# Causal attention in a fused decoder: scores a second time with keys as rows, the maximum folded into the product

## Chip, cores and metric

One core of one Trainium2 chip. The metric is the device time of one execution of the whole program, in microseconds (us); the kernel before was run three times, and its median is compared.

## The reference

The program is a decoder of two layers over 4 sequences of 256 tokens with 256 features, in float32. The change touches one part of it, the self-attention of layer 1 (its code is not repeated in full; it is the usual one):

- `q, k, v` are three products of the normalised tokens with `w_project` (768 x 256), split into 16 heads of 16 features;
- scores are `q k^T / 4`, later keys are masked out for each query (causal), a softmax is taken over the keys;
- the heads' outputs `softmax x v` go side by side through `w_out` (256 x 256) and are added to the tokens.

Ahead of it come a gated linear recurrence, a token-dependent expert choice with the context matrices and a ternary linear layer; behind it grouped-query attention with fp8-rounded inputs and a mixture of experts.

## The kernel before

Three stages follow one another, each ended by a barrier of all engines: `front_stage` (up to the rounded inputs of the second attention), `group_attention_stage` and, twice, `mixed_experts_stage`. Only `front_stage` is touched. Each engine's program is written out by hand, in order; engines meet at semaphores. PSUM banks are handed out by `Fills`: `plan_front` names every fill of each of the 8 banks in order, and TensorE's `claim` of a fill waits until the fill before it in that bank has been drained. What TensorE finished is awaited with `wait_full`, what was drained with `wait_drained`.

The tokens are cut in two halves `h` of 512 tokens (2 sequences). The attention runs in 16 steps (`STEPS`); step i is one half h, one sequence s, one of two blocks j of 128 feature rows and one parity e, and handles 4 heads (`HG`): in a block of 128 rows there are 8 heads of 16 rows, and the queries `qT` are kept once for each parity, with the rows of the other parity zeroed, so that a product over 32 rows yields one head. `kT` is kept once.

The loop of TensorE (from `for i in range(STEPS + 3)` in `_(pe)`) does in pass i:

- `score(i + 1, pair)`, twice: for two heads, four products of 32 rows (128 queries x 128 keys and 128 x 256 keys for the later queries; L590), then four masks of 128x128 added by a product of the identity with `causal16` (L593, L594). Each head fills one of banks 0 to 3 (a ring).
- `turn_probs(i - 1)`: 12 turns of 128x128 into banks 4 to 6 (L608).
- `average(i - 2)`: eight products, values as the stationary operand of 32 columns, 256 and 128 columns of turned probabilities streaming (L623, L627), into bank 7, drained once in two steps.
- what is inserted: for the second half `heads_in(1, what)` with what = x, q, k, v at the end of passes 2 to 5 (`C_SPLIT`; L438, L575, L553), `heads_out(0)` (the output projection of the first half, L553) at the end of pass 10 (`OUT_STEP`), the turn of the tokens for the next stage at pass 13 (`QUANT_STEP`, L438), `heads_out(1)` at pass 18.

VectorE takes the negated row maxima of each pair from PSUM (`row_max`, L1015), the reciprocals of the sums (`invert`, L1022), copies two of three banks of turned probabilities (`take_probs`, L1029) and, every second pass, the heads' outputs (`take_heads`, L1035); between these stand `take_keys(1)` (L1008), `mixing` at pass 6, the addition of the projection (`add`, L880), the norms Q1 and Q2 of the first half at passes 11 and 12 (statistics L850, root on GpSimd L1165, L858) and four times `quantise` (L1041 to L1046) from pass 15 on. ScalarE computes the exponentials with the maximum as a bias and the sum as a by-product (`exps`, L757) and copies one bank of turned probabilities (`take_probs`, L765), and takes the inserted queries and values. GpSimd multiplies the probabilities by the reciprocals (`scale_probs`, L1188), takes the roots and the last step of the quantising (`split`, L1194). All tiles of the stage lie in `c.work`, so that their names in the profile are `work`.

Of the kernel before, what the change touches and what calls it, by code (L numbers as in the profile page):

```python
# [27 lines left out]
ALU = mybir.AluOpType  # L28
# [173 lines left out]
class Fills:  # L202
# [4 lines left out]
    def __init__(self, sem, banks):  # L207
        self.full = [sem(f"full{b}") for b in range(banks)]
        self.drained = [sem(f"drained{b}") for b in range(banks)]
        self.place, self.had = {}, [0] * banks  # L210

    def plan(self, bank, name):
        self.place[name] = (bank, self.had[bank])
        self.had[bank] += 1

    def claim(self, pe, name):

        bank, before = self.place[name]
        if before:
            pe.wait_ge(self.drained[bank], before)  # L220
        return bank
# [28 lines left out]
OUT_STEP, QUANT_STEP = 10, 13  # L250
# [3 lines left out]
def plan_front(f):  # L254
# [49 lines left out]
    ring, at = list(range(4)), 0  # L304
    take(*[("S", 0, n) for n in range(HG)])
    for n, name in enumerate((("xT", "T", 1, 0), ("xT", "T", 1, 1), ("Yt", 1, 0), ("Yt", 1, 1))):
        f.plan(4 + n, name)
    for i in range(STEPS + 3):
        if i + 1 < STEPS:
            take(*[("S", i + 1, n) for n in range(HG)])  # L310
        if 0 <= i - 1 < STEPS:
            for m in range(3):
                f.plan(4 + m, ("P", i - 1, m))
        if 0 <= i - 2 < STEPS and i % 2 == 0:
            f.plan(7, ("O", (i - 2) // 2))
        for h in range(2):
            if h == 1 and i in C_SPLIT:
                what = C_SPLIT[i]
                take(*[("xT", "C", 1, k) if what == "x" else (what, 1, k) for k in range(2)])
            if i == OUT_STEP + NG * h:  # L320
                take(("Yc", h, 0), ("Yc", h, 1))
            if h == 0 and i == QUANT_STEP:
                take(("xT", "Q", 0, 0), ("xT", "Q", 0, 1))
    take(("xT", "Q", 1, 0), ("xT", "Q", 1, 1))


def front_stage(nc, c, a):

    with Stage(nc) as st:
# [19 lines left out]
        lowered, inverted, scaled = st.sem("lowered"), st.sem("inverted"), st.sem("scaled")  # L349
# [20 lines left out]
        probs = [c.work[:, s:s + 3, :].rearrange("p a n -> p (a n)").rearrange("p (h n) -> p h n", h=HG) for s in (36, 39, 12)]  # L370
        pT = [c.work[:, s:s + 3, :] for s in (30, 33)]
# [27 lines left out]
        T_COLS = (slice(0, P), slice(P, P + S))  # L399

        with nc.Block() as block:
# [29 lines left out]
            def _(pe):  # L431
# [147 lines left out]
                def score(i, pair):  # L579
# [5 lines left out]
                    heads = (2 * pair, 2 * pair + 1)  # L585
                    banks = [fills.claim(pe, ("S", i, n)) for n in heads]
                    for t in range(2):
                        for n, bank in zip(heads, banks):
                            rows = slice(32 * n, 32 * n + 32)
                            pe.matmul(c.ps[:, bank, T_COLS[t]], qT[h][rows, 2 * j + e, s * S + t * P:s * S + (t + 1) * P],  # L590
                                      kT[h][rows, j, s * S:s * S + (t + 1) * P], start=t == 0, stop=False, skip_group_check=True)
                    for n, bank in zip(heads, banks):
                        pe.matmul(c.ps[:, bank, 0:P], c.ident16[:], c.causal16[:], start=False, stop=True, skip_group_check=True)  # L593
                        last = pe.matmul(c.ps[:, bank, 2 * P:3 * P], c.ident16[:], c.causal16[:], start=False, stop=True,  # L594
                                         skip_group_check=True)
                        fills.filled(last, ("S", i, n))

                def turn_probs(i):
                    ring = probs[i % 3]
                    for m in range(3):  # L600
                        pe.wait_ge(scaled, 4 * i + (2 * m + 2 if m < 2 else 4))
                        bank = fills.claim(pe, ("P", i, m))
                        for n in range(4):
                            if m < 2:
                                head, cols = 2 * m + n // 2, slice(n % 2 * P, n % 2 * P + P)
                            else:
                                head, cols = n, slice(2 * P, 3 * P)
                            last = pe.transpose(c.ps[:, bank, n * P:(n + 1) * P], ring[:, head, cols], c.ident[:])  # L608
                        fills.filled(last, ("P", i, m))

                def average(i):
# [6 lines left out]
                    for m in range(3):  # L618
                        fills.wait_drained(pe, ("P", i, m))
                    turned_ = pT[i % 2]  # L620
                    for n in range(HG):
                        cols = slice(j * P + 32 * n, j * P + 32 * n + 32)
                        pe.matmul(c.ps[32 * n:32 * n + 32, bank, 0:S], v_tok[h][:, e, 2 * s, cols],  # L623
                                  turned_[:, n // 2, n % 2 * S:(n % 2 + 1) * S], start=e == 0, stop=False, skip_group_check=True)
                    for n in range(HG):
                        cols = slice(j * P + 32 * n, j * P + 32 * n + 32)
                        last = pe.matmul(c.ps[32 * n:32 * n + 32, bank, P:S], v_tok[h][:, e, 2 * s + 1, cols],  # L627
                                         turned_[:, 2, n * P:(n + 1) * P], start=False, stop=e == 1, skip_group_check=True)
                    if e == 1:
                        fills.filled(last, name)  # L630

# [33 lines left out]
                for i in range(STEPS + 3):  # L665
# [18 lines left out]
            def _(act):  # L684
# [50 lines left out]

                def take_values(h):
# [12 lines left out]
                def exps(i, pair):  # L749
                    act.wait_ge(lowered, 4 * i + 2 * pair + 2)  # L750
                    if i >= 3 and pair == 0:
                        fills.wait_full(act, ("P", i - 3, 2))
                    for n in (2 * pair, 2 * pair + 1):
                        bank = fills.bank(("S", i, n))
                        for t in range(2):
                            at = 4 * pair + 2 * t + n % 2
                            last = act.activation(probs[i % 3][:, n, T_COLS[t]], c.ps[:, bank, T_COLS[t]], ACT.Exp,  # L757
                                                  bias=c.neg_max[:, i % 3, at:at + 1],
                                                  accum_out=c.row_sum[:, i % 3, at:at + 1])
                        fills.drain(last, ("S", i, n))  # L760

                def take_probs(i):
                    name = ("P", i, 0)
# [1276 lines left out]
```

## Time and profile before

| | us |
|---|---|
| three runs | 1126.52, 1126.57, 1121.99 (median 1126.52) |
| the profiled execution | 1118.19 |
| its span | 1116.6 |
| TensorE busy in the span | 963.2 (86%) |
| VectorE busy | 695.8 (62%) |
| ScalarE busy | 606.6 (54%) |
| GpSimd busy | 179.7 (16%) |

Times are microseconds from the span's start. PE is TensorE's matmul, PEld its load of the stationary operand, DVE VectorE, ACT ScalarE, POOL GpSimd. L590 is line 590 of the kernel before. A float32 product shows as two records, so that four products are x8. PEclk is the clock granted to TensorE as a share of 2.4 GHz. In a timeline each row has start, time until the last end, engine, line, what is written and read, the count, and in brackets how long the engine sat idle before it and what ended that.

### The profile page before, as it was taken

What the parts mean: (1) busy time and instruction counts of PE and PEld (TensorE: products, weight loads), DVE (VectorE), ACT (ScalarE), POOL (GpSimd) and SP (SyncE); (2) the same over time, 40 slices, a digit from 0 to 9 for tenths busy, and PEclk for the clock granted to TensorE, in tenths of its full rate; (3) what the DMA queues carried; (4) which work ended last, traced back from release to release, by engine and by line L of the source; (5) the groups of instructions that cost most, each with busy time, mean ns of one, the idle gap of its engine ahead of it and who ended that gap; (6) DMA issues with size and microseconds to landing.
All of it is one profiled execution on the core that took longest, in us unless ns stands there. A gap on an engine that the chain in (4) does not pass through costs nothing. (4 is left out here: it accounts for less than half of the span.)

```text
span 1116.6 us, 16174 instructions
## 1 busy us (share of the span) xinstructions
PE 963.2 (86%) x5510; PEld 737.8 (66%) x5510; DVE 695.8 (62%) x1600; ACT 606.6 (54%) x2294; POOL 179.7 (16%) x187
## 2 busy tenths in 40 slices
PE   6989987887605699999999999999999999759597
PEld 3656655565404678888887888788888787544354
DVE  4555535466862367677676767676767676646554
ACT  4342325554522486767676767677776766413131
POOL 2000214343530110101101010101010101000000
PEclk9999997998857799999999999999999999869889
DMA  6000000000005110010010100100100000000000
GB/s 194 1 1 1 1 0 1 1 1 1 1 0 168 58 58 1 1 57 1 1 57 2 50 8 1 58 1 1 58 1 1 1 1 1 1 1 0 19 0 19
DMA packets 23121, 23.21 MB, mean 21 GB/s; under 512 B 3009, under 2 KB 22018, under 8 KB 23042
## 3 DMA queue, kind: packets, MB, share of 16 engines
q1 hardware_dynamic: 22944, 22.17, 6.2%
q8 instruction: 44, 0.72, 0.3%
q14 instruction: 35, 0.29, 0.1%
q10 hardware_dynamic: 98, 0.03, 0.0%
HBM read 21.15 MB, written 1.05 MB: 20 GB/s over the span
## 5 line engine op out<-in xcount | busy, mean ns | idle before, releaser
L1562 ACT ACTIVATE probs<-ps,score_bias 128x256 f32<-128x256 f32 x256 | 117.4, 484 | 112.7 <-DVE score_bias L1639 112.7
L1393 PE MATMUL ps<-w_hi,xq 128*128 128x256 f32 (+1 forms) x512 | 131.4, 297 | 7.0 <-DVE heads L1624 5.2
L1393 PE MATMUL ps<-w_lo,xq 128*128 128x256 f32 (+1 forms) x512 | 122.2, 281 | 0.0
L1449 PE MATMUL ps<-kT,qT 128*128 128x256 f32 x512 | 118.5, 385 | 3.2 <-ACT qT L1530 3.2
L1624 DVE TENSOR_TENSOR heads<-ps,head_rstd 128x384 f32<-128x384 f32 x128 | 62.4, 550 | 92.5 <-POOL head_rstd L1685 92.5
L1438 PE MATMUL ps<-probsT,values 128*128 128x512 f32 x256 | 117.1, 601 | 0.8 <-issue 0.8
L1449 PEld LDWEIGHTS ps<-kT,qT 128*128 128x128 f32 x512 | 97.0, 194 | 16.3 <-issue 3.9
L1517 ACT ACTIVATE squares<-ps 128x128 f32<-128x128 f32 x384 | 106.5, 323 | 0.7
L1393 PEld LDWEIGHTS ps<-w_hi,xq 128*128 128x128 f32 x512 | 99.1, 194 | 8.4 <-DVE heads L1624 5.6
L1639 DVE TENSOR_REDUCE score_bias<-ps 128x2 f32<-128x512 f32 x128 | 88.5, 692 | 23.4 <-PE ps L1449 23.4
L1393 PEld LDWEIGHTS ps<-w_lo,xq 128*128 128x128 f32 x512 | 99.0, 193 | 0.8
L1517 ACT ACTIVATION_READ_ACCUMULATOR squares<-ps 128x1 f32 x384 | 93.6, 255 | 0.0
L1684 POOL TENSOR_SCALAR head_sum<-head_sum 128x12 f32<-128x12 f32 x32 | 6.5, 202 | 527.6 <-ACT values L1519 527.6
L1414 PE MATMUL ps<-ident,probs 128*128 128x128 f32 x512 | 71.9, 282 | 18.3 <-DVE probs L1649 8.9
L1460 PE MATMUL ps<-wp_hi,cat 128*128 128x256 f32 x256 | 76.4, 335 | 4.0 <-DVE cat L199 4.0
L1438 PEld LDWEIGHTS ps<-probsT,values 128*128 128x128 f32 x256 | 46.9, 193 | 48.2 <-issue 48.2
L1414 PEld LDWEIGHTS ps<-ident,probs 128*128 128x128 f32 x512 | 57.4, 143 | 29.4 <-DVE probs L1649 22.7
L1649 DVE TENSOR_SCALAR probs<-probs,score_inv 128x256 f32<-128x256 f32 x256 | 73.0, 349 | 2.3
L1685 POOL TENSOR_TENSOR head_rstd<-head_sum,minus_half 128x12 f32<-128x12 f32 x32 | 72.6, 2269 | 2.7
L1550 ACT ACTIVATE cat_y<-ps,vec_inv 128x256 bf16<-128x256 f32 x128 | 57.0, 525 | 25.5 <-PE ps L1438 24.8
L1403 PE MATMUL ps<-w_x,ctxT 128*128 128x256 f32 x256 | 67.4, 387 | 0.0
L1460 PE MATMUL ps<-wp_lo,cat 128*128 128x256 f32 x256 | 63.8, 286 | 0.0
(242 smaller groups left out, 1998.0 us busy)
## 6 DMA issues: line engine op xcount, KB each, us to landing
raw_p<-in_L_xattn_wproj_dram SPq DMA_DIRECT2D x16, 256.0 KB, 3.7
raw_w<-in_L_xattn_wq_dram SPq DMA_DIRECT2D x8, 256.0 KB, 2.8
raw_w<-in_L_xattn_wqx_dram SPq DMA_DIRECT2D x8, 256.0 KB, 3.1
raw_w<-in_L_xattn_w_kv_x_dram SPq DMA_DIRECT2D x16, 128.0 KB, 3.4
x_all<-in_x_dram SPq DMA_DIRECT2D x2, 512.0 KB, 6.5
work<-in_ctx_dram SPq DMA_DIRECT2D x1, 1024.0 KB, 8.7
raw_w<-in_L_xattn_wk_dram SPq DMA_DIRECT2D x8, 128.0 KB, 3.0
raw_w<-in_L_xattn_wv_dram SPq DMA_DIRECT2D x8, 128.0 KB, 3.4
```

Of the source, the lines that this page charges most:

```text
L1393: last = pe.matmul(c.ps[:, bank, at:at + width], x, w[:, par, k, col:col + width], start=k == 0 and m == 0, stop=k == KD - 1 and m == 1)
L1403: last = pe.matmul(c.ps[:, bank, 256:512], c.ctxT[:, b, k, t * P:(t + 1) * P], c.w_x[:, par, k, :], start=k == 0, stop=k == KD - 1)
L1414: last = pe.transpose(c.ps[:, bank, i * P:(i + 1) * P], c.probs[:, side, i // 2, i % 2, kt * P:(kt + 1) * P], c.ident[:])
L1438: last = pe.matmul(c.ps[:, bank, :], c.values[:, o.seq_of_average, kt, side, :], c.probsT[:, 2 * side + kt, :], start=kt == 0, stop=kt == 1)
L1449: last = pe.matmul(c.ps[:, bank, t * S:(t + 1) * S], c.qT[:, side, h, t * P:(t + 1) * P], c.kT[:, side, :], start=True, stop=True)
L1460: last = pe.matmul(c.ps[:, bank, t * D:(t + 1) * D], c.cat[:, i, t * P:(t + 1) * P], w[:, par, i, :], start=i == 0 and m == 0, stop=i == 3 ...
L1517: act.activation(c.squares[:, t, 3 * i + h, :], c.ps[:, bank, h * HD:(h + 1) * HD], ACT.Square, accum_out=c.head_sum[:, t, 3 * i + h:3 * i ...
L1562: last = act.activation(c.probs[:, side, h, t, :], c.ps[:, ring.bank(j), t * S:(t + 1) * S], ACT.Exp, bias=c.score_bias[:, i:i + 1], accum ...
L1624: proj.drain(v.tensor_tensor(c.heads[:, o.par, t, 3 * i:3 * i + 3, :], c.ps[:, proj.bank(2 * t + i), 0:3 * HD].rearrange("p (h n) -> p h n ...
L1639: v.tensor_reduce(c.score_bias[:, i:i + 2], c.ps[:, bank, :].rearrange("p (t n) -> p t n", n=S), AX.X, ALU.max, negate=True).then_inc(bias ...
L1649: ins = v.tensor_scalar(p, p, c.score_inv[:, 4 * side + i:4 * side + i + 1], None, ALU.mult)
L1685: pool.tensor_tensor(rstd, total, c.minus_half[:], ALU.pow).then_inc(rstd_ready, 1)
```

## The change

The probabilities are no longer turned. Scores are computed twice. The first set serves only for the row maxima, which VectorE writes, negated, into a zeroed tile `best` at the column of a feature row that the head doesn't use (the other parity's). Two turns of `best` on TensorE give 128x256 of PSUM that hold the negated maxima in those rows; VectorE adds them to the queries (`lift`). The keys are now kept once per parity, with a row of ones at the matching place (`take_keys`, now on ScalarE), so that the second product, with keys as rows and queries as columns, is score minus maximum. Its exponential (128x384 in one operation per head) is the turned probability, not normalised. The average gets eight more products with a tile of ones (`ones32`), which yield the sums in the same rows as the outputs, and `take_heads` takes their reciprocal (128x256) and multiplies. `invert`, `scale_probs`, `turn_probs` and `take_probs` go.

Banks 0 to 5 are used in three pairs, in turn by the first and the second scores and by what is inserted; bank 6 holds the turned maxima, bank 7 outputs and sums. The loop has 18 passes instead of 19; the average follows one pass after the scores instead of two; the projection of the first half is put in pass 9 and the tokens' turn in pass 12 instead of 10 and 13.

```diff
-OUT_STEP, QUANT_STEP = 10, 13
+OUT_STEP, QUANT_STEP = 9, 12
...
+    def plan_pair(self, bank, name):
+        self.place[name] = (bank, self.had[bank])
+        self.beside[name] = (bank + 1, self.had[bank + 1])
+        self.had[bank] += 1
+        self.owed[bank + 1] = (bank, self.had[bank])
...
+    def next_pair():
+        nonlocal at
+        at += 1
+        return (0, 2, 4)[(at - 1) % 3]
...
+    for i in range(STEPS + 2):
         if i + 1 < STEPS:
-            take(*[("S", i + 1, n) for n in range(HG)])
+            for pair in range(2):
+                f.plan_pair(next_pair(), ("S", i + 1, pair))
+        if i < STEPS:
+            for pair in range(2):
+                f.plan_pair(next_pair(), ("ST", i, pair))
...
-        kT = [c.work[:, b + 4:b + 6, :] for b in base]
+        kT = [c.work[:, b + 12:b + 16, :] for b in base]
...
+                def turn_best(i):
+                    for pair in range(2):
+                        fills.wait_drained(pe, ("S", i, pair))
+                    name = ("T", i)
+                    bank = fills.claim(pe, name)
+                    for t in range(2):
+                        last = pe.transpose(c.ps[:, bank, t * P:(t + 1) * P], best[i % 2][:, t, :], c.ident[:])
+                    fills.filled(last, name)
+
+                def score_turned(i, pair):
+                    h, s, j, e = group(i)
+                    fills.wait_drained(pe, ("T", i))
+                    name = ("ST", i, pair)
+                    first = fills.claim(pe, name)
+                    for t in range(2):
+                        for n in range(2):
+                            rows = slice(64 * pair + 32 * n, 64 * pair + 32 * n + 32)
+                            pe.matmul(c.ps[:, first + n, T_COLS[t]], kT[h][rows, 2 * j + e, s * S + t * P:s * S + (t + 1) * P],
+                                      lifted[i % 2][rows, t * P:S], start=t == 0, stop=False, skip_group_check=True)
+                    for n in range(2):
+                        for at in (0, S):
+                            last = pe.matmul(c.ps[:, first + n, at:at + P], c.causal16[:], c.ident16[:], start=False, stop=True,
+                                             skip_group_check=True)
+                    fills.filled(last, name)
...
+                    for t in range(2):
+                        for total in range(2):
+                            for n in range(HG):
+                                cols = slice(j * P + 32 * n, j * P + 32 * n + 32)
+                                weights = c.ones32[:, e, :] if total else v_tok[h][:, e, 2 * s + t, cols]
+                                last = pe.matmul(c.ps[32 * n:32 * n + 32, bank, total * S + t * P:(total + 1) * S], weights,
+                                                 pT[i % 2][:, n, T_COLS[t]], ...)
...
                     if i + 1 < STEPS:
                         score(i + 1, 0)
                         score(i + 1, 1)
+                    if i < STEPS:
+                        score_turned(i, 0)
+                        score_turned(i, 1)
                     if 0 <= i - 1 < STEPS:
-                        turn_probs(i - 1)
-                    if 0 <= i - 2 < STEPS:
-                        average(i - 2)
+                        average(i - 1)
+                    if i + 1 < STEPS:
+                        turn_best(i + 1)
...
+                    for n in range(2):
+                        last = act.activation(pT[i % 2][:, 2 * pair + n, :], c.ps[:, first + n, 0:S + P], ACT.Exp)
+                    fills.drain(last, ("ST", i, pair))
...
                     bank = fills.wait_full(v, name)
-                    fills.drain(v.tensor_copy(oT[h][:, j, s * S:(s + 1) * S], c.ps[:, bank, 0:S]), name)
+                    order.link(v.reciprocal(c.row_inv[:], c.ps[:, bank, S:2 * S]))
+                    fills.drain(v.tensor_tensor(oT[h][:, j, s * S:(s + 1) * S], c.ps[:, bank, 0:S], c.row_inv[:], ALU.mult), name)
...
+                for i in range(STEPS + 2):
                     if i + 1 < STEPS:
                         row_max(i + 1, 0)
+                        row_max(i + 1, 1)
+                        lift(i + 1)
+                    if 0 <= i - 1 < STEPS and i % 2 == 0:
+                        take_heads(i - 1)
+                    if i == OUT_STEP:
                         add("Yc", 0)
+                    if i == 7:
                         mixing()
                     if i == OUT_STEP + 1:
                         layernorm("Q1", 0, x[0], xn[0], None)
                     if i == OUT_STEP + 2:
                         layernorm("Q2", 0, xn[0], twice[0], normed[0])
-                    if 0 <= i - QUANT_STEP - 2 < len(KINDS):
-                        quantise(0, i - QUANT_STEP - 2)
+                    if 0 <= i - QUANT_STEP - 1 < len(KINDS):
+                        quantise(0, i - QUANT_STEP - 1)
```

On ScalarE `exps(i, pair)` also waits that the average of step i - 2 has read its buffer, and what is inserted in pass i is taken in the same pass instead of the next.

## Rows read from the trace of the kernel before

**Rows 1.** Busy time by stretch: length, PE, PEld, DVE, ACT, POOL busy, PEclk, DMA, GB/s.

```profile
171.82:297.45 125.63, 99.54 (x873) 69.19 (x873) 75.42 (x196) 67.83 (x274) 57.45 (x72) 0.87 0.01 1
178.00:187.00 9.00, 6.76 (x36) 5.00 (x36) 4.33 (x11) 4.90 (x23) 5.87 (x8) 0.51 0.00 1
```

**Rows 2.** Timeline, TensorE in passes 6 to 8.

```profile
224.61 0.92 PE L590 MATMUL ps<-work 32*128 32x128 f32 x8
...
225.47 0.10 PEld L593 LDWEIGHTS ps<-causal,ident 128*128 128x128 bf16 x1 [0.33 <-issue]
...
225.80 0.92 PE L590 MATMUL ps<-work 32*128 32x128 f32 x8
...
226.89 1.48 PE L608 MATMUL ps<-ident,work 128*128 128x128 f32 x12
...
228.30 0.64 PE L623 MATMUL ps<-work 128*32 128x256 f32 x8
...
228.75 0.40 PE L627 MATMUL ps<-work 128*32 128x128 f32 x8
...
229.88 0.92 PE L590 MATMUL ps<-work 32*128 32x128 f32 x8 [0.73 <-ACT work L757]
...
235.58 0.92 PE L590 MATMUL ps<-work 32*128 32x128 f32 x8 [0.73 <-ACT work L757]
```

**Rows 3.** The same timeline, ScalarE: copy of 512 columns, sum read, exponential of 256.

```profile
227.53 0.60 ACT L765 ACTIVATE work<-ps 128x512 f32<-128x512 f32 x1 [2.15 <-PE ps L608]
...
228.28 0.20 ACT L757 ACTIVATION_READ_ACCUMULATOR work<-ps,neg_max 128x1 f32 x1
...
228.37 0.48 ACT L757 ACTIVATE work<-ps,neg_max 128x256 f32<-128x256 f32 x1
```

**Rows 4.** Timeline of TensorE alone, around what is inserted in passes 3 to 5.

```profile
199.87 0.40 PE L627 MATMUL ps<-work 128*32 128x128 f32 x8
200.21 3.70 PE L575 MATMUL ps<-xT,w_q1T 128*128 128x512 f32 x8
...
216.06 0.92 PE L590 MATMUL ps<-work 32*128 32x128 f32 x8 [2.53 <-DVE work L1008]
...
220.96 3.72 PE L553 MATMUL ps<-w_v1T,xT 128*128 128x256 f32 x16
```

**Rows 5.** Timeline, the norm ahead of the loop and the start of pass 1.

```profile
175.96 1.38 DVE L858 TENSOR_SCALAR xn<-x_all,half_mv,half_rstd 128x256 f32<-128x256 f32 x4 [1.43 <-POOL half_rstd L1165]
...
180.23 1.65 PE L590 MATMUL ps<-work 32*128 32x128 f32 x8 [5.98 <-ACT work L757]
```

**Rows 6.** Timeline, norm Q1, the maxima behind it, starts of passes 13 and 14.

```profile
265.16 1.40 DVE L850 BATCH_NORM_STATS2 half_stats<-x_all 128x6 f32<-128x256 f32 x4
...
268.38 1.38 DVE L858 TENSOR_SCALAR xn<-x_all,half_mv,half_rstd 128x256 f32<-128x256 f32 x4 [1.41 <-POOL half_rstd L1165]
...
269.90 1.00 DVE L1015 TENSOR_REDUCE neg_max<-ps 128x2 f32<-128x256 f32 x2
...
272.80 1.65 PE L590 MATMUL ps<-work 32*128 32x128 f32 x8 [3.31 <-ACT work L757]
...
282.11 0.92 PE L590 MATMUL ps<-work 32*128 32x128 f32 x8 [0.94 <-ACT work L757]
```

**Rows 7.** Groups by line and form, VectorE, 165 to 295: busy us, mean ns, idle before.

```profile
L1022 DVE RECIPROCAL row_inv<-row_sum 128x4 f32<-128x4 f32 x32 | 5.5, 171 | 3.7 <-ACT work L757 3.5
...
L1035 DVE COPY work<-ps 128x256 f32<-128x256 f32 x7 | 2.9, 416 | 1.6 <-PE ps L627 1.6
```

**Rows 8.** The users of one tile: count, duration in ns least/median/most, start, form.

```profile
L931 DVE RECIPROCAL vec_inv<-vec x1: 515/515/515, 35.6 to 35.6; 128x57 f32<-128x57 f32 x1
```

**Rows 9.** Timeline, end of the loop: last exit, projection of half two, its addition.

```profile
296.98 0.42 DVE L1035 COPY work<-ps 128x256 f32<-128x256 f32 x1
...
297.45 6.35 PE L553 MATMUL ps<-w_outT,work 128*128 128x256 f32 x16 [2.33 <-DVE work L1035]
...
304.89 1.41 DVE L880 TENSOR_TENSOR x_all<-x_all,ps 128x256 f32<-128x256 f32 x4
```

More of the change, by code:

```diff
@@ L220, in claim @@
             pe.wait_ge(self.drained[bank], before)
+        if self.beside[name]:
+            other, count = self.beside[name]
+            pe.wait_ge(self.drained[other], count)
         return bank
@@ L584, in score @@
                             fills.wait_drained(pe, ("k", h, n))
-                    heads = (2 * pair, 2 * pair + 1)
-                    banks = [fills.claim(pe, ("S", i, n)) for n in heads]
+                    name = ("S", i, pair)
+                    first = fills.claim(pe, name)
                     for t in range(2):
[L588 to L609, printed above, removed]
+                        for n in range(2):
+                            rows = slice(64 * pair + 32 * n, 64 * pair + 32 * n + 32)
+                            pe.matmul(c.ps[:, first + n, S_COLS[t]], qT[h][rows, 2 * j + e, s * S + t * P:s * S + (t + 1) * P],
+                                      kT[h][rows, 2 * j + e, s * S:s * S + (t + 1) * P], start=t == 0, stop=False,
+                                      skip_group_check=True)
@@ new lines, in score @@
+                    for n in range(2):
+                        for at in (0, 2 * P):
+                            last = pe.matmul(c.ps[:, first + n, at:at + P], c.ident16[:], c.causal16[:], start=False, stop=True,
+                                             skip_group_check=True)
+                    fills.filled(last, name)
+                def turn_best(i):
+                    for pair in range(2):
+                        fills.wait_drained(pe, ("S", i, pair))
[4 more added lines that the diff above has]
+                    fills.filled(last, name)
@@ L749, in exps @@
                 def exps(i, pair):
[L750 to L763, printed above, removed]
-                    bank = fills.wait_full(act, name)
-                    fills.drain(act.activation(pT[i % 2][:, 0, :], c.ps[:, bank, :], ACT.Copy), name)
+                    first = fills.wait_full(act, ("ST", i, pair))
+                    if i >= 2 and pair == 0:
+                        if i % 2:
+                            fills.wait_full(act, ("O", (i - 2) // 2))
+                        else:
+                            act.wait_ge(averaged, (i - 2) // 2 + 1)
+                    for n in range(2):
+                        last = act.activation(pT[i % 2][:, 2 * pair + n, :], c.ps[:, first + n, 0:S + P], ACT.Exp)
+                    fills.drain(last, ("ST", i, pair))
                 def take_affine(h):
@@ L826, in _ @@
                         exps(i, 1)
-                    what = C_SPLIT.get(i - 1)
+                    what = C_SPLIT.get(i)
                     if what == "x":
@@ L1031, in take_heads, with lift @@
+                def lift(i):
+                    h, s, j, e = group(i)
+                    name = ("T", i)
+                    bank = fills.wait_full(v, name)
+                    if i >= 2:
+                        fills.wait_full(v, ("ST", i - 2, 1))
+                    fills.drain(v.tensor_tensor(lifted[i % 2], qT[h][:, 2 * j + e, s * S:(s + 1) * S], c.ps[:, bank, 0:S], ALU.add),
+                                name)
                 def take_heads(i):
@@ L1147, in constants @@
                     pool.tensor_copy(c.ident16[:], c.ident[:])
+                    order.wait()
+                    for e in range(2):
+                        pool.memset(c.ones32[:, e, HD1 * e:HD1 * (e + 1)], 1.0)
                     order.link(pool.memset(c.causal[:], 0.0))
```

180 lines of the change are left out of this document (84 added, 96 removed).

## The prediction

> **What bounds the kernel now.** I read the engine busy times of the changed stretch first, then TensorE's timeline there, then ScalarE's and VectorE's. "Pass i" is one turn of the loop over steps; pass i begins with the score products of step i+1. From pass 0 (171.8) to the output projection of the second half (297.5) the loop takes 125.6 us, at a mean granted clock of 0.87 (of 2.4 GHz); TensorE is busy 99.5, VectorE 75.4, ScalarE 67.8, GpSimd 57.5 [rows 1]. No engine is full. A quiet pass shows why: on TensorE the first score pair starts at 224.61, the second at 225.80, the turns of probabilities at 226.89, the average at 228.30 and 228.75 [rows 2]. Where nothing is waited for, the next work starts 0.34 us after the average's second half (199.87 to 200.21 [rows 4]). So scores are 2.28 (in each pair 0.33 is the gap ahead of the masks at 225.47), turns 1.41, average 0.45 + 0.34 = 0.79: 4.48 us of work at full clock. But passes start at 229.88 and 235.58, 5.70 us apart, and TensorE waits 0.73 for ScalarE ahead of each [rows 2]: the score banks come free only after the exponentials, two per head and each with a read of its sum [rows 3]. The old pass is a chain: exponentials, score pair, turn, copy. The remaining time sits in a first pass of 8.4 us (to 180.23), in inserted work, and in waits of 2.5 and 3.3 us for VectorE and what follows it [rows 4 to 6].
>
> **TensorE's bill per pass.** The 12 turns go (-1.41). A second set of score products and masks comes, of the same number, widths and row tiles as the first: +2.28. The average gets eight more products for the row sums, of the same shapes as its eight: +0.79. Two turns of the maxima: 2/12 of 1.41, +0.24. Sum 4.48 + 1.90 = 6.38 us. Full-clock work of a pass is thus above the 5.7 that the old chain took.
>
> **The other engines.** ScalarE: eight exponentials and eight sum reads, with one copy, become four exponentials of 128x384. That form has no row; between 0.48 (256 columns) and 0.60 (512) [rows 3] I take 0.54, the middle, so about 2 us a pass instead of 4, far below 6.4. The keys' copy moves to ScalarE, before the values; it idles there, and the 2.5 us wait for VectorE's copy in pass 5 [rows 4] goes. GpSimd loses its scaling; its queue then holds only roots and splits, in the same order, and no DMA moves. A few fills and one reduction more at the stage's start have tens of us until they are used. VectorE keeps its maxima (1.0 us for the two of a pair [rows 6]), loses two copies and two reciprocals a pass, and gains one addition (0.42, as the copy of 128x256 [rows 7]). Every second pass it also takes a reciprocal of 128x256 and a multiply (0.42). The reciprocal is the unknown: 128x4 takes 0.171, 128x57 takes 0.515 [rows 7, 8]; the slope is 6.5 ns an element, so 0.17 + 252 x 0.0065 = 1.8 us. Lower end 0.4 (at the pace of the copy), upper end 2.3 (0.515 x 256/57). I take 1.8, the line through two rows of the same operation; the heads' exit is then 2.2 us.
> The Trainium skill, "VectorE: DVE Perf Modes", section "First, the fixed hardware budget", has reciprocals run an iterative divide repeated eight times; by its 0.96 GHz that is an estimate of 2.1 us (256 x 8 cycles), 0.3 more per exit. The row of 57 elements agrees roughly (6.5 ns an element against 8.3). By the page the sum would be 1.5 us more, over the five exits that cost time below.
>
> **The new wait.** Three bank pairs are now shared. The second turned pair of pass i takes the pair that the first score pair of the same pass filled, so it waits for that pair's two maxima (1.0 us). TensorE wants it 3.4 us into the pass. Queued ahead of those maxima on VectorE are the previous addition, the heads' exit, norms, quantising; behind the wait stand the average, the turn of maxima and all later work.
> - After a pass with an exit: addition done 0.6 into the pass, exit 2.2, maxima 1.0: 3.9 - 3.4 = 0.5 to 0.6 us of stall, in passes 7 and 9, and 0.2 in pass 8 for the mixing (about 1.9 us of small operations, an estimate from some twelve at the 0.17 of a small one [rows 7]). Where an insert lies between, none.
> - Norm Q1, now in pass 10 behind an exit: 4.6 us (265.16 to 269.76 [rows 6]). Exit and norm hold the maxima of pass 11 until 0.6 + 2.2 + 4.6 + 1.0 = 8.4, wanted at 3.4: a stall of 5.1. Before, the same norm cost 3.3 [rows 6].
> - Norm Q2, in pass 11: 2.6 more in pass 12.
>
> **The sum.** Pass 0 starts at 172.1 (two turns later than 171.8). Its second turned pair waits for the maxima behind the norm that ended at 177.3 [rows 5], some 0.5 later now: 178.8, after 3.4 us idle. Then half clock (the 1.2 GHz level): four score products read 1.65 against 0.92 [rows 2, 5], and such a stretch lasted from about 178 to 187 at 0.51 [rows 1]. So pass 0 is 9.4 and pass 1 8.2; pass 2 starts at 189.7. Passes 2 to 13: 12 x 6.38 = 76.6; inserts: two of eight turns (1.41 x 8/12 with the last one's tail, 1.1 each), queries and keys 3.6 each, values and the first projection 3.7 each [rows 4], 16.8; small stalls 1.4; pass 11 adds 5.1 idle and 2.7 of half clock, pass 12 2.6 and 1.6. Pass 14 starts at 189.7 + 76.6 + 16.8 + 1.4 + 7.8 + 4.2 = 296.5. Before it started at 282.11 [rows 6]: 14.4 later. Pass 14 with a 0.9 stall (quantising ahead of the maxima) ends at 303.8, the last average at 309.8. But three quantisings now precede the last exit where two did, one held by a split on GpSimd: the exit ends near 314.6, against 297.4 [rows 9]. Projection at half clock to 321.9, additions to 322.8; before they ended at 306.3 [rows 9]. **Net +16.5 us.** Against the profiled execution's own 1118.2 us that is 1134.7. The median of the runs shown, 1126.5, lies 8.3 above that execution; on the median I forecast 1143.0.
>
> **Rivals.** A change under 0.5% (5.6 us) can't be told from none here.
> 1. **Break-even**: VectorE's queue doesn't bite. For it: nothing yet shows a long reciprocal on 256 elements. With 0.4 for it, exits shrink by 1.4; small stalls go, and the norm stall, pass 14 and the last exit each get 1.4 back: about -6, and with less half clock -8. If the norms were hidden too, the loop is work alone: 172.1 + 3.4 + 16 x 6.38 + 16.8 + 2.5 = 296.9, as before: 1126. Against it: the two reciprocal rows, and the old norm's own wait.
> 2. **Faster**: TensorE's work is smaller than its bill, because the sums' column tiles run beside the values' and steady work keeps the clock up. It decides in the average: 1.18 instead of 1.56 us a pass gives -6, on top of break-even, and a projection at full clock -4: 1116. It needs the norm stalls gone as well. For it: the clock of 0.87 [rows 1] has 16 us in it. Against: the eight present products already use all four column tiles at once (0.45, 0.34).
> 3. **Much slower**: stalls return in every pass and the clock falls after them, as its mean of 0.87 [rows 1] shows that it did before. A quarter of the 76.6 us at half clock adds 19: 1162. Against: the old quiet pass held 1.4 us of turns and over 0.7 of waiting, mine 0.24 and at most 0.6.
>    The Trainium skill, "TensorE: Matmul & The Clock Gate", "Part 4: PE-mode transpose", says that turns in transpose mode don't count as busy time in the way that products do; by it the clock would be safer than the rows alone tell, and this rival's price would fall to nothing. No row separates the two.
> 4. The change doesn't remove the turns: excluded, the diff drops the function.
>
> **Chances.** Forecast 0.80; break-even 0.10, of which a little counts as slower; faster 0.06; much slower 0.04. So faster by over 0.5% 0.07, within 0.5% 0.10, slower by over 0.5% 0.83. Range: down to break-even's upper part (1126), up to the forecast with five further falls of the clock at 1.5 us and a reciprocal of 2.3: 1143 + 7.5 + 2 = 1152.
>
> **What would show it.** Right: TensorE's quiet pass 6.4 us, its stalls ahead of the second turned pair, released by the maxima; a reciprocal near 1.8 us; the projection of the second half starting near 315; ScalarE idle over half of the loop; GpSimd nearly empty. Wrong: a pass under 6 us, an average of 16 products below 1.3, a reciprocal near 0.4, or a loop that ends before 303.

## The result, and the profile after

The changed kernel takes 1141.55 us (median of 4 runs, 1137.43 to 1142.40), the kernel before 1124.26 beside it (4 runs, 1121.74 to 1126.57): a ratio of 1.0147, 95% interval 1.0108 to 1.0186, so 16.5 us slower by the ratio (17.3 between the two medians). The profiled executions took 1142.4 and 1118.2, spans of 1140.6 and 1116.6.

Of the 24.0 us between the two spans, 5.1 lie ahead of the loop, and most of them belong to the execution, not to the change. Busy time by stretch (length, PE, PEld, DVE, ACT, POOL busy, PEclk, DMA, GB/s), first 80 to 90 of the kernel before, then the same stretch of an experiment, `keys_act`, whose code up to the loop does the same work, save that two copies, which the kernel before starts at 147.7 and 149.3, run on ScalarE:

```profile
80.00:90.00 10.00, 10.00 (x44) 8.06 (x43) 4.04 (x13) 1.08 (x2) 1.54 (x4) 1.00 0.00 0
```

```profile
80.00:90.00 10.00, 10.00 (x37) 8.54 (x37) 1.04 (x3) 0.00 (x0) 1.21 (x2) 0.71 0.00 0
```

At a granted clock of 0.71 there that kernel began its loop at 176.24 where the kernel before began it at 171.82; the changed kernel had 0.70 and began at 176.89. Of the ten profiled executions of experiments seven began it at 176 to 177, at 0.69 to 0.73 in that stretch, and three (`no_recip`, `no_max`, `before_gaps_turn14`) near 174, at 0.83 to 1.00. The clock differs before either kernel reaches those copies. So the profiled execution of the kernel before began its loop earlier than any other; that this is why it lies 6 us under its median is likely but not shown. The two kernels are compared from each loop's own start.

The same view of the changed kernel, its whole loop and two stretches of it:

```profile
176.89:322.58 145.69, 132.09 (x1351) 87.89 (x1350) 72.87 (x158) 42.17 (x88) 9.95 (x9) 0.87 0.01 1
183.50:197.90 14.40, 14.35 (x96) 9.18 (x96) 3.35 (x7) 2.62 (x6) 0.00 (x0) 0.50 0.00 1
280.35:297.90 17.55, 17.55 (x131) 11.15 (x132) 6.35 (x20) 2.62 (x6) 1.20 (x2) 0.51 0.00 1
```

The loop took 125.63 [rows 1] and takes 145.69, 20.1 more; from the projection's start to the end of the additions behind it 8.85 became 7.36. GpSimd's 57.5 us are 10, ScalarE's 67.8 are 42, and TensorE has 32.6 more: the change does what it says. The mean clock is 0.87 in both, but in the changed kernel the low clock is gathered in a few stretches, of which two are shown, at half clock from end to end.

A quiet pass (nothing inserted, nothing waited for), on TensorE's timeline: pass 8 and the start of pass 9, masks left out:

```profile
248.82 0.92 PE L621 MATMUL ps<-work 32*128 32x128 f32 x8
...
250.01 0.92 PE L621 MATMUL ps<-work 32*128 32x128 f32 x8
...
251.19 0.92 PE L647 MATMUL ps<-work 32*128 32x256 f32 x8
...
252.37 0.92 PE L647 MATMUL ps<-work 32*128 32x256 f32 x8
...
253.56 0.64 PE L669 MATMUL ps<-work 128*32 128x256 f32 x8
254.01 0.61 PE L669 MATMUL ps<-work,ones 128*32 128x256 f32 x8
254.44 0.40 PE L669 MATMUL ps<-work 128*32 128x128 f32 x8
254.66 0.40 PE L669 MATMUL ps<-work,ones 128*32 128x128 f32 x8
254.99 0.44 PE L636 MATMUL ps<-ident,work 128*128 128x128 f32 x2
255.36 0.92 PE L621 MATMUL ps<-work 32*128 32x128 f32 x8
```

Read the starts: scores 2.37 (248.82 to 251.19), turned scores 2.37 (to 253.56), average and sums 1.43 (to 254.99), turn of the maxima 0.37 (to 255.36). Sum 6.54 us, with no wait, where the old pass was 5.70 with 0.73 of waiting in it [rows 2].

The two norms, on the same timeline:

```profile
176.89 0.92 PE L621 MATMUL ps<-work 32*128 32x128 f32 x8
...
183.56 1.65 PE L647 MATMUL ps<-work 32*128 32x256 f32 x8 [3.05 <-issue]
...
186.10 1.65 PE L621 MATMUL ps<-work 32*128 32x128 f32 x8
...
197.92 1.27 PE L621 MATMUL ps<-work 32*128 32x128 f32 x8
...
272.03 0.92 PE L621 MATMUL ps<-work 32*128 32x128 f32 x8
...
280.35 1.65 PE L647 MATMUL ps<-work 32*128 32x256 f32 x8 [4.71 <-issue]
...
285.81 1.65 PE L621 MATMUL ps<-work 32*128 32x128 f32 x8
```

Both waits stand ahead of the second turned pair (L647), where the prediction put them. Behind the first, four score products of pass 1 read 1.65, the duration at half clock, to its end (11.82 us long). From 280.35 on the same holds through pass 12 (12.75), though nothing is waited for in it. VectorE's timeline says what holds the second:

```profile
272.14 0.42 DVE L1080 TENSOR_TENSOR work<-work,ps 128x256 f32<-128x256 f32 x1 [3.15 <-PE ps L636]
272.48 1.75 DVE L1087 RECIPROCAL row_inv<-ps 128x256 f32<-128x256 f32 x1
274.26 0.42 DVE L1088 TENSOR_TENSOR work<-ps,row_inv 128x256 f32<-128x256 f32 x1
274.60 1.39 DVE L902 BATCH_NORM_STATS2 half_stats<-x_all 128x6 f32<-128x256 f32 x4
...
277.82 1.38 DVE L910 TENSOR_SCALAR xn<-x_all,half_mv,half_rstd 128x256 f32<-128x256 f32 x4 [1.41 <-POOL half_rstd L1214]
279.23 1.95 DVE L1070 TENSOR_REDUCE work<-ps 128x2 f32<-128x256 f32 x4
```

First the exit, in which VectorE takes the heads' outputs (272.48 to 274.60), then norm Q1 (to 279.23), and only then the maxima for which TensorE waits. Ahead of the addition at 272.14 VectorE had been idle for 3.15 us: there was room, a little too early. Before the projection the same engine holds the last exit, behind the third quantising (316.81 on):

```profile
316.81 1.94 DVE L1094 TENSOR_SCALAR work<-work 128x1024 bf16<-128x1024 bf16 x1 [0.54 <-ACT work L834]
...
320.32 1.75 DVE L1087 RECIPROCAL row_inv<-ps 128x256 f32<-128x256 f32 x1
322.10 0.42 DVE L1088 TENSOR_TENSOR work<-ps,row_inv 128x256 f32<-128x256 f32 x1
322.44 0.44 DVE L1094 TENSOR_SCALAR work<-work 128x1024 bf16<-128x1024 bf16 x1
```

```profile
322.58 6.57 PE L584 MATMUL ps<-w_outT,work 128*128 128x256 f32 x16 [5.20 <-DVE work L1088]
```

By part of the loop, in us (before, after, forecast):

| part | before | after | forecast |
|---|---|---|---|
| passes 0 and 1 | 15.96 | 21.03 | 17.6 |
| passes 2 to 10 | 68.40 | 74.11 | 74.5 |
| passes 11 to 13 | 25.93 | 33.06 | 32.3 |
| pass 14 to the projection's start | 15.34 | 17.49 | 18.1 |
| loop | 125.63 | 145.69 | 142.5 |

### The profile page after: what moved, and what is told of

Its sections match the earlier page's. It is cut to its first block and busy times, and to the rows that moved or that the text cites. A ratio compares the mean times of both kernels' runs of the same rounds, so it can differ in the third digit from the quotient of the medians.

```text
span 1140.6 us, 16805 instructions
## 1 busy us (share of the span) xinstructions
PE 998.9 (88%) x5990; PEld 759.4 (67%) x5990; DVE 687.1 (60%) x1557; ACT 578.2 (51%) x2094; POOL 127.8 (11%) x127
## 5 line engine op out<-in xcount | busy, mean ns | idle before, releaser
L1487 PE MATMUL ps<-kT,qT 128*128 128x256 f32 x512 | 115.8, 379 | 3.2 <-ACT qT L1568 3.2
L1452 PE MATMUL ps<-ident,probs 128*128 128x128 f32 x512 | 72.7, 284 | 18.1 <-DVE probs L1687 8.6
L815 ACT ACTIVATE work<-ps 128x384 f32<-128x384 f32 x64 | 27.9, 488 | 89.3 <-PE ps L651 89.3
```

Source lines behind the costliest of these rows:

```text
L1452: last = pe.transpose(c.ps[:, bank, i * P:(i + 1) * P], c.probs[:, side, i // 2, i % 2, kt * P:(kt + 1) * P], c.ident[:])
L1487: last = pe.matmul(c.ps[:, bank, t * S:(t + 1) * S], c.qT[:, side, h, t * P:(t + 1) * P], c.kT[:, side, :], start=True, stop=True)
```

## The experiments

Theory A: TensorE's bill of 6.5 us a pass, the two norms queued ahead of maxima, and the half clock behind each such wait. Theory B: VectorE's queue sets the loop in every pass, above all by the exits with their long reciprocal. Theory C: the clock falls for another reason than these waits, so that only the idle time would come back ("Rival C" of the expectations). Theory D, of which no expectation speaks: it is the second set of products itself, and a version without waits would still be slower than the kernel before. Ratios are against the kernel before; the loop runs from the first score pair of pass 0 to the projection's start.

| label | loop, us | median, us | ratio, 95% |
|---|---|---|---|
| changed kernel | 145.69 | 1141.55 | 1.0147, 1.0108 to 1.0186 |
| no_sums | 140.98 | 1134.11 | 1.0094, 1.0065 to 1.0123 |
| no_recip | 137.24 | 1129.01 | 1.0064, 1.0037 to 1.0090 |
| c_norm | 135.53 | 1131.04 | 1.0067, 1.0043 to 1.0091 |
| q_norm | 133.27 | 1126.49 | 1.0036, 1.0012 to 1.0060 |
| no_max | – | 1085.19 | 0.9668, 0.9632 to 0.9705 |
| late_quant | 142.83 | 1136.27 | 1.0132, 1.0088 to 1.0176 |
| gaps | 120.51 | 1115.16 | 0.9938, 0.9915 to 0.9960 |
| keys_act | 122.62 | 1121.17 | 0.9986, 0.9965 to 1.0008 |
| before_gaps | 118.66 | 1116.07 | 0.9953, 0.9934 to 0.9971 |
| before_gaps_turn14 | 117.81 | 1112.21 | 0.9924, 0.9897 to 0.9950 |

**no_sums**: the products of the row sums are left out.

```diff
-                        for total in range(2):
+                        for total in range(1):
...
-                    order.link(v.reciprocal(c.row_inv[:], c.ps[:, bank, S:2 * S]))
+                    order.link(v.reciprocal(c.row_inv[:], c.ps[:, bank, 0:S]))
```

> Leaves out the eight products with the tile of ones in each average; the reciprocal is taken of the outputs instead, so the result is not normalised. Theory A (TensorE's work per pass sets the loop): the average shrinks from 1.6 to 0.8 us, a quiet pass from 6.5 to 5.75, 16 passes give 12.6 us back: about 1129. Rival B (VectorE's queue, reciprocal and maxima, sets the loop): TensorE only waits longer ahead of the second turned pair, under 3 us come back.

The average is one row now, and the pass from it to the next:

```profile
248.46 0.92 PE L621 MATMUL ps<-work 32*128 32x128 f32 x8
...
253.19 0.86 PE L669 MATMUL ps<-work 128*32 128x256 f32 x16
...
254.34 0.92 PE L621 MATMUL ps<-work 32*128 32x128 f32 x8
```

```profile
196.32:208.57 12.25, 12.25 (x76) 8.20 (x75) 4.07 (x7) 2.34 (x5) 0.00 (x0) 0.50 0.00 0
```

A pass of 5.88: the sums cost 0.66 a pass, which TensorE's work sets and B would not give. But the loop came 4.7 us shorter, not 10.5. Most of the difference is one pass: the half clock that follows pass 0's wait went on through pass 2, which took 12.25 where it took 7.76. Pass 14 to the projection stayed at 17.48, for VectorE holds the last exit. So the expected 12.6 us were missed: by the ratios it is 6.

**no_recip**: the heads' exit only copies, the normalisation is left out.

```diff
-                    order.link(v.reciprocal(c.row_inv[:], c.ps[:, bank, S:2 * S]))
-                    fills.drain(v.tensor_tensor(oT[h][:, j, s * S:(s + 1) * S], c.ps[:, bank, 0:S], c.row_inv[:], ALU.mult), name)
+                    fills.drain(v.tensor_copy(oT[h][:, j, s * S:(s + 1) * S], c.ps[:, bank, 0:S]), name)
```

> Leaves out the reciprocal and the multiplication, the outputs are only copied (not normalised). Theory A: the reciprocal's 1.75 us counts only where it is queued ahead of norm Q1 (pass 11) and ahead of the last projection, with half clock behind the first: 4 to 6 us back, 1136 to 1138. Rival B: all eight count, 14 us back, about 1128.

```profile
274.20 0.92 PE L647 MATMUL ps<-work 32*128 32x256 f32 x8 [2.92 <-issue]
```

The loop is 8.5 us shorter and the time 9 by the ratios, between A (4 to 6) and B (14), so A's number was missed too. The wait behind norm Q1 fell by 1.8 (4.71 to 2.92), one reciprocal; with it pass 11 took 11.08 and pass 12 11.52 (13.78 and 12.75 before the edit), and from pass 14 to the projection, which read 3.72, full clock, 14.18 (17.49). Quiet passes stayed at 6.54: B's cost in every exit isn't there. A reciprocal costs where a wait is already open, and there it also costs the clock.

**c_norm** and **q_norm**: the norm ahead of the loop, or norms Q1 and Q2, are split at their wait for GpSimd and each part is put into VectorE's gap ahead of the addition (`lift`).

```diff
-                layernorm_x("C", 1)
...
+                    if i == 0:
+                        take_moments("C", 1, x[1])
+                    if i == 1:
+                        normalise("C", 1, x[1], xn[1], normed[1])
```

> The norm of the second half ahead of the loop (L1214/L910 group, 4.6 us) is cut in two and put into VectorE's gap between maxima and addition in passes 0 and 1. Theory A: the 3.0 us idle in pass 0 and the half clock behind it in passes 0 and 1 (9.2 and 11.8 us against 6.5) go: 8 us back, about 1134. Rival C (the clock falls there anyway, from the waits of the ternary layer ahead of the loop): only the 3 us idle come back.

```diff
+                    if i == OUT_STEP + 1:
+                        take_moments("Q1", 0, x[0])
+                    if i == OUT_STEP + 2:
+                        normalise("Q1", 0, x[0], xn[0], None)
+                        take_moments("Q2", 0, xn[0])
+                    if i == OUT_STEP + 3:
+                        normalise("Q2", 0, xn[0], twice[0], normed[0])
...
-                    if i == OUT_STEP + 1:
-                        layernorm("Q1", 0, x[0], xn[0], None)
-                    if i == OUT_STEP + 2:
-                        layernorm("Q2", 0, xn[0], twice[0], normed[0])
```

> Norms Q1 and Q2 of the first half are cut into statistics and scaling and put ahead of the addition, in VectorE's gap of passes 10 to 12, no longer behind exit and addition. Theory A: the 4.7 us idle in pass 11 and the half clock through passes 11 and 12 (13.8 and 12.8 us against 6.5 and 7.6) go: 12 us back, about 1130. Rival C (the clock falls without idle too, the work of the new pass brings it down): 5 us back. Rival B: the wait moves to the next pass, nothing back.

TensorE's timeline, the starts of passes 0 to 2 of c_norm, and passes 11 and 12 of q_norm:

```profile
176.39 0.92 PE L621 MATMUL ps<-work 32*128 32x128 f32 x8
...
181.34 0.92 PE L621 MATMUL ps<-work 32*128 32x128 f32 x8
...
187.88 0.92 PE L621 MATMUL ps<-work 32*128 32x128 f32 x8
```

```profile
271.99 0.92 PE L621 MATMUL ps<-work 32*128 32x128 f32 x8
...
275.67 0.92 PE L647 MATMUL ps<-work 32*128 32x256 f32 x8
...
278.66 0.92 PE L621 MATMUL ps<-work 32*128 32x128 f32 x8
...
286.07 0.92 PE L621 MATMUL ps<-work 32*128 32x128 f32 x8
```

Passes 11 and 12 are 6.67 and 7.41 (13.78 and 12.75 before the edit): 12.4 us of loop, of which the recorded wait was 4.71. In c_norm passes 0 and 1 are 4.95 and 6.54 (9.21 and 11.82): 9.5 us for a wait of 3.05, and the loop 10.2 shorter. By the ratios the two gave 9.0 and 12.5 us, as A expected (8 and 12), and no arithmetic was removed. Rival C of either expectation falls: far more than the idle time came back.

**no_max**: the first set of scores, the maxima, their turns and the addition are left out, and the queries are scaled by a further quarter (the lines for this and for the plan of the banks are not shown).

```diff
-                        score(i + 1, 0)
-                        score(i + 1, 1)
...
-                        turn_best(i + 1)
...
-                                      lifted[i % 2][rows, t * P:S], start=t == 0, stop=False, skip_group_check=True)
+                                      qT[h][rows, 2 * j + e, s * S + t * P:(s + 1) * S], start=t == 0, stop=False, skip_group_check=True)
...
-                        row_max(i + 1, 0)
-                        row_max(i + 1, 1)
-                        lift(i + 1)
```

> Leaves out the first scores, the maxima, their turn and the addition: the turned scores are made of the queries alone (scaled by a further 1/4 so that the exponentials stay finite). Theory A: a pass loses 2.4 us of scores and 0.4 of the turn, 6.54 becomes 3.8; without maxima nothing on VectorE is waited for, passes 11 and 12 too. 16 x 2.75 = 44, 12 for the norms, 8 for the first passes, less what the norms now hold at their own place: 50 to 60 us back, about 1083. Rival B (VectorE or ScalarE sets the pass once the scores are halved: four exponentials of 0.44 and the chain product, exponential, average): pass about 5, 35 us back, about 1103.

```profile
211.16 0.92 PE L642 MATMUL ps<-work 32*128 32x256 f32 x8
...
215.01 0.92 PE L642 MATMUL ps<-work 32*128 32x256 f32 x8
```

Passes of 3.80 to 3.85, as A's sum has it (2.37 + 1.43), and by the ratios 54 us back where 50 to 60 were expected: the maximum, with the products that exist only to find it, is 2.7 us of each pass of 6.54.

**late_quant**: of the four quantisings the third goes behind the last exit too, where the fourth already stood.

```diff
-                    if 0 <= i - QUANT_STEP - 1 < len(KINDS):
+                    if i in (QUANT_STEP + 1, QUANT_STEP + 2):
...
+                    if i == STEPS:
+                        quantise(0, 2)
+                        quantise(0, 3)
```

> The changed kernel with one thing moved: the third and fourth quantising stand behind the last exit instead of the third ahead of it. Theory A: the last projection starts 2.9 us sooner after the start of pass 14 (14.6 instead of 17.5 us), passes as in the changed kernel; 2 to 3 us back in the time. Rival (the fourth and third quantising then hold the addition behind the projection): nothing back, the end of the additions where it was.

```profile
319.83 3.72 PE L584 MATMUL ps<-w_outT,work 128*128 128x256 f32 x16 [2.34 <-DVE work L1088]
```

The projection starts at 319.83 instead of 322.58 and reads 3.72 instead of 6.57; its additions end at 326.87 instead of 329.94, 3.1 us sooner. The rival, an end where it was, falls, but the 2.8 us that the projection itself gained don't show in the end of the additions, ahead of which VectorE now has the quantisings. The ratios differ by 0.0015 (1.7 us) and their intervals overlap, so what of it reaches the end isn't settled.

**gaps**: the changed kernel with the three edits above together.

> The changed kernel with all three norms cut and put into VectorE's gap, and two of the four quantisings behind the last exit. Theory A: the gains of the two runs add (the loop 145.7 - 10.2 - 12.4 = 123), and the last projection starts 2 us sooner: about 1139 - 9 - 12 - 2 = 1116. Rival C (TensorE then runs at a lower clock for want of nothing but idle): no more than the better of the two, 1126.

```profile
176.79:297.30 120.51, 117.45 (x1351) 79.56 (x1350) 69.34 (x154) 42.05 (x88) 7.87 (x8) 1.00 0.01 2
```

This row, against that of the changed kernel, takes the 25.2 us apart. The same 1351 matrix instructions are recorded, and they are busy 117.45 instead of 132.09: 14.6 us were half clock. Idle time went from 13.6 to 3.1: 10.5 us were waits. The loops of c_norm, q_norm and late_quant were 10.2, 12.4 and 2.9 us shorter, 25.5 in sum, so the three costs hardly overlap. At 1115.16 this kernel is faster than both, by 0.6% against the kernel before. Theory C falls, for with these waits gone the clock is 1.00 through the loop; and theory D falls, as far as it said that the products alone make the change slower than the kernel before.

**keys_act**: the kernel before with the keys' copy on ScalarE, the one part of the change that stands alone.

```diff
-                        fills.drain(v.tensor_copy(kT[h][:, j, :], c.ps[:, bank, :]), name)
+                        fills.drain(act.activation(kT[h][:, j, :], c.ps[:, bank, :], ACT.Copy), name)
```

> The kernel before with the keys' copy moved to ScalarE, alone. Theory A: the 2.5 us wait in pass 5 goes, and half clock behind it: 2.5 to 4 us faster than before. If the start of the loop lies at 171.8 here, the 5 us that all but one of the changed kernels lose ahead of the loop belong to the change; at 176 they belong to the execution.

```profile
216.46 0.92 PE L590 MATMUL ps<-work 32*128 32x128 f32 x8
...
224.58 0.92 PE L590 MATMUL ps<-work 32*128 32x128 f32 x8
```

Pass 5 is 8.12 instead of 12.34 and the wait of 2.53 [rows 4] is gone; other passes gave 1.2 back (loop 3.0 shorter), and the time can't be told from no change; the expected 2.5 to 4 us are not shown.

**before_gaps**: keys_act with the same split of the norms, at the ends of passes 0, 1 and 11 to 13 of the old order.

```diff
+                    if i == 0:
+                        take_moments("C", 1, x[1])
+                    if i == 1:
+                        normalise("C", 1, x[1], xn[1], normed[1])
...
-                        layernorm("Q1", 0, x[0], xn[0], None)
+                        take_moments("Q1", 0, x[0])
...
+                        normalise("Q1", 0, x[0], xn[0], None)
+                        take_moments("Q2", 0, xn[0])
+                    if i == OUT_STEP + 3:
+                        normalise("Q2", 0, xn[0], twice[0], normed[0])
```

> The kernel before with the keys on ScalarE and the same three norms cut in two, at the end of VectorE's passes 0 and 1, 11 to 13. Theory A: the old loop's waits at the same places go: pass 0 and 1 (8.4 and 7.6) fall to about 6 each, pass 5 by 2.5, passes 12 to 14 by 5: 10 to 12 us faster than before, about 1111. Rival: the roots on GpSimd stand ahead of its scaling of probabilities, so that the wait moves there: under 4 us.

```profile
275.37 1.97 PE L438 MATMUL ps<-ident,work 128*128 128x128 f32 x8 [4.75 <-DVE work L867]
277.26 1.65 PE L590 MATMUL ps<-work 32*128 32x128 f32 x8
```

By the ratio 5.3 us faster than the kernel before, where A expected 10 to 12; its loop is 4.0 shorter than that of keys_act. For norm Q2 is now late for its own reader: the turns in pass 13 (L438) wait 4.75 for it, and half clock follows.

**before_gaps_turn14**: those turns a pass later.

```diff
-            if h == 0 and i == QUANT_STEP:
+            if h == 0 and i == QUANT_STEP + 1:
...
-                    if i == QUANT_STEP:
+                    if i == QUANT_STEP + 1:
...
-                    if i == QUANT_STEP + 1:
+                    if i == QUANT_STEP + 2:
```

> As before_gaps, with the turn of the next stage's tokens one pass later (14). Theory A: the 4.75 us in which TensorE waited for norm Q2 in pass 13 there and the half clock behind it go: the loop 118.7 falls to about 113, the time to 1111 to 1112, ratio 0.990. Rival: the tail takes it back, since the quantising of the first half then starts later and holds the last addition on VectorE: ratio stays at 0.995.

```profile
173.78:291.59 117.81, 100.78 (x873) 69.54 (x872) 75.97 (x194) 68.91 (x276) 57.25 (x72) 0.87 0.01 1
```

The wait for norm Q2 is gone and pass 13 is 7.06 (11.62), but the loop of 117.81 is only 0.85 shorter, not the some 5 expected: other stretches of this execution read half clock (mean 0.87 in the loop, 0.90 in before_gaps). One of them is pass 2, with the same code and the same waits of TensorE ahead of it as in before_gaps (1.84 us and 0.46): 9.16 us at 0.60 here, 7.31 at 1.00 there. At 1112.21 it is the fastest version run that leaves nothing out, 25 us under the changed kernel by the ratios. Its interval overlaps those of before_gaps and gaps, so the order of these three isn't settled.

## Why the prediction was right or wrong

- **Sign and size**: forecast 1143.0, measured 1141.55. The net of the loop and its end was forecast as +16.5 and is +18.6 in the two profiled executions, from each loop's start (153.05 against 134.48 to the end of the additions). That the time came out within 1.5 us is in part luck: passes 0 and 1 took 3.4 us more than summed, passes 2 to 10, the last exit and what follows it took some 0.4, 0.6 and 0.8 less, and the median of the kernel before, on which the net was added, was 2.3 us lower with the fourth run.
- **TensorE's bill**: 6.38 forecast, 6.54 measured. The average with its sums was put at 0.45 + 0.34 + 0.79 = 1.58 and is 1.43, since the added products bring no second tail (0.64 for the sums, by no_sums 0.66); the turn of the maxima was put at 0.24 and is 0.37, and the two sets of scores are 2.37 each, not 2.28. The errors nearly cancel: passes 2 to 10 took 74.1 where 74.5 was summed.
- **The reciprocal**: 1.8 forecast by the line through two rows, 1.751 measured:

```profile
L1087 DVE RECIPROCAL row_inv<-ps 128x256 f32<-128x256 f32 x8 | 14.0, 1751 | 0.0
```

  By the divide repeated eight times of the Trainium skill's "VectorE: DVE Perf Modes", "First, the fixed hardware budget", the prediction had an estimate of 2.1; the measurement decides for the line.
- **The exponential**: 0.54 forecast, 0.488 measured; ScalarE sat idle ahead of it for 89.3 us in all, so the difference costs nothing.

```profile
L815 ACT ACTIVATE work<-ps 128x384 f32<-128x384 f32 x64 | 27.9, 488 | 89.3 <-PE ps L651 89.3
```

- **The new wait**: its place was right (second turned pair, behind the maxima), its sizes 3.4 and 5.1 forecast, 3.05 and 4.71 measured. The small stalls after an exit were put at 0.5 to 0.6; pass 7, 6.67 long, has 0.13 more than a quiet one. The second turned pair is wanted 3.55 into the pass (242.15 + 2.37 + 1.18), not 3.4, and the exit begins 0.45 into it (242.60), not 0.6; that is nearly all of the difference. (The prediction's own terms, 0.6 + 2.2 + 1.0, are 3.8 and not 3.9, so its stalls were 0.4 and 5.0.)
- **The step that failed** is "then half clock ... such a stretch lasted from about 178 to 187": it took the length of one stretch of the kernel before for that of the new one, and gave pass 1 8.2 us (6.4 of work and 1.8 of half clock). Pass 1 took 11.82, at a clock of 0.50 throughout; pass 0 was right (9.4 forecast, 9.21). In the old stretch TensorE waited until 180.23 and worked at half clock only to 186.5 or so; in the new one it worked at half clock from 183.56 to 197.9. The rows of the kernel before:

```profile
184.00:186.00 2.00, 2.00 (x13) 2.00 (x13) 1.02 (x2) 0.57 (x2) 1.32 (x2) 0.50 0.00 0
188.00:190.00 2.00, 1.64 (x20) 1.08 (x18) 0.86 (x2) 1.25 (x6) 1.54 (x2) 1.00 0.00 0
```

  So a wait of 5.98 us [rows 5] had some 6 us of work at half clock behind it, and the new one of 3.05 had 14.4. Behind norm Q1 the same term was too small: pass 12 had been given 2.6 of wait and 1.6 of half clock; it had no wait at all and the half clock for its whole length, to 297.9. The sum of pass 12 (11.7 forecast with the inserted turns, 12.75 measured) hid that its parts were wrong. Of the change's loop 14.6 us are half clock by gaps, while the prediction counted 1.3 in pass 0 (2.7 for 1.4 of work), 1.8 in pass 1, 2.7 and 1.6, so 7.4. Why this clock stays low longer in one stretch than in another is open.
- **The last exit**: 18.1 forecast from pass 14 to the projection, 17.5 measured. The projection at half clock was given 7.3 and took 6.57. One operation of a quantising took 1.94 instead of 0.44, while GpSimd had one of its own.
- **Rivals**: break-even needed a reciprocal of 0.4, which isn't there; but its second part, norms hidden, was built: it had that loop at 124.8, and gaps measured 120.5. "Faster" needed an average of 1.18: 1.43. "Much slower" was right that the clock falls behind stalls, but not in every pass: the low clock stands behind three waits (181.5 to 199, 277 to 298, 321.5 to 323). The rule of the Trainium skill's "TensorE: Matmul & The Clock Gate", "Part 4: PE-mode transpose", that such turns don't count as busy time, remains open here: the mean clock is 1.00 in gaps, with few turns, and 0.87 in before_gaps_turn14, with twelve a pass, but the latter also waits 0.73 us in its quiet passes, and no run parts the two.

## What to carry to other kernels

When a restructuring gives two uses of one buffer pair to a pass, look for what else is queued ahead of the operation that frees it: here the norm ahead of the loop and norms Q1 and Q2, where the old order had them, cost 22.6 of the 25.2 us that the loop could lose, and moving them, with one quantising, turned a change of +1.5% into one of -0.6%. A wait on TensorE is to be priced with what it does to the clock behind it (here 3 us of waiting cost 9.5, 4.7 cost 12.4). And a fix that a new version needs is to be tried on the old one as well: with its norms and the keys' copy moved, the old kernel was as fast (0.9953 against 0.9938, and a loop of 118.66 us against 120.51), so the new form of the probabilities itself has won nothing that these runs can show.

## What the runs showed of the hardware

- After a wait of 3.05 us TensorE ran at half clock for 14.4 us of unbroken work, and after 4.71 us for 17.6. With the row sums left out the first stretch lasted to 208.57, some 10 us longer. The kernel before waited 5.98 us and had some 6 us of work at half clock behind it. How long it lasts isn't given by the wait alone, and not by the code either: pass 2 of before_gaps and before_gaps_turn14, with the same code and waits, read 1.00 and 0.60. In after, q_norm and late_quant, however, the first stretch was the same to half a microsecond (181.5 to 199).
- An elementwise operation of VectorE on 128x1024 bf16 took 1.94 us where its twin took 0.44, while GpSimd's operation on a tile of that shape ran (316.35, 2.12 us long). In the kernel before the same operation took 2.23 at 297.31, with GpSimd's at 297.14 for 2.12. The float32 reciprocal at 320.32 took its usual 1.75 beside GpSimd's at 320.48.
- Float32 reciprocal costs 6.3 ns an element of a partition between 4 and 256 columns ((1751 - 171) / 252), and 1751 ns is 4.2 times the copy of that size [rows 7].
- The same code ahead of the loop took 2.3 us more in one execution than in another (before_gaps 176.08, before_gaps_turn14 173.78), with a granted clock of 0.72 against 0.83 between 80 and 90.
